# Relu attention rewritten in five steps: turned scores with the maximum put in by a product, sums by ones, folded centring

## Chip, core and metric

One core of one Trainium2 chip runs the whole program, eight stages one after the other. The metric is the device time of one execution in microseconds. The time before is 12321.45 us, the median of 3 runs (12317.96 to 12321.62).

## What is computed

The program is a vision tower over 128 images of 169 tokens with 128 features. Only one stage of it matters here, the relu attention of layer 1 with the layer norm behind it:

```python
SCALE, LN_EPS = 16 ** (-0.5), 0.001
q = relu(x @ Wq + bq) * SCALE
k = relu(x @ Wk + bk)
v = relu(x @ Wv + bv)
scores = einsum('bsd,btd->bst', q, k)
attn = softmax(scores, axis=-1)
ctx = einsum('bst,btd->bsd', attn, v)
out = relu(ctx @ Wo + bo)
mu, var = mean(out), variance(out)          # over the features
y = (out - mu) * rsqrt(var + LN_EPS) * gamma + beta
h = layernorm(h + y)                        # eps 1e-5, no gain
```

There is one head over all 128 features, so the scores of an image are 169 x 169.

## The kernel before

The stage is `relu_attention_stage` (L1842). Activations of all images lie in `H` in SBUF, features on partitions, tokens in columns; H(m) is image m's 169 columns. The five weights are loaded once, ahead of the loop. Nothing is moved by DMA in the loop.

Each engine has a program of its own, written as Python generators. A step yields a number, its place in the turn, and `weave` sorts the steps of up to three images by these numbers into one program per engine. `drive` (L763) makes the turns: turn m holds `prepare` of image m, `heads` of image m-1 and `finish` of image m-2. Each engine runs its turn strictly in the order written, and semaphores hold the dependences between engines. The loop has two turns in its body, since buffers alternate.

- `prepare`: TensorE makes Q and K in one PSUM bank `pp` (L1900), ScalarE puts scale, bias and Relu on both (L1927, L1928), TensorE makes V with tokens on partitions, 128 and 41 of them (L1905, L1906), VectorE adds a bias that is spread over the partitions and takes the maximum with 0 (L1953 to L1957). GpSimd copies H(m) to `hc` for it (L1880).
- `heads` is the class `Heads` (L790) with one head in two groups of 105 and 64 queries. For each group: scores (L852), maximum over keys on VectorE (L951), Exp with that as bias and the sum read out (L922), reciprocal (L987), scaling (L992), two transposes on TensorE (L864, L865) and two copies (L938). Then two products with V (L890, L891) and a ScalarE copy (L1935).
- `finish`: output product (L1916), Relu (L1941), then two norms of the class `Norm` (L699), `ra` and `rz`, both in bank `fa`. A norm is: mean by a product with `avg` (L722), subtraction (L754), square on GpSimd (L731), variance by a product (L725), Ln and Exp (L738, L740), multiplication (L760). `ra` ends with gain and offset on ScalarE (L746), and GpSimd adds H (L1890); `rz` ends in H(m).

The output product of the next image waits for `rz_lnv`, the Ln of the second norm of this one, because both use `fa`:

```python
pe.wait_ge(r["at"], m + 1)
pe.wait_ge(r["rz_lnv"], m)
nc.tensor.matmul(fa[:, 0:NT], w[:, 3, :], at[:, s, :], start=True, stop=True).then_inc(r["wo"], 1)
```

A float32 product is two records in the trace, each with a weight load of its own. "128*41" in a row is rows of the array by columns of the weights.

Of the kernel before, what the change touches and what calls it, by code (L numbers as in the profile page):

```python
# [20 lines left out]
P = 128  # L21
# [677 lines left out]
class Norm:  # L699

    NAMES = ("mean", "xc", "sq", "var", "lnv", "rstd", "xn", "out")

    def __init__(self, c, r, ctx, tag, bank, eps, gain=None, offset=None):
        self.c, self.r, self.tag, self.bank, self.eps, self.gain, self.offset = c, r, tag, bank, eps, gain, offset
        self.xc, self.sq, self.rs = (ctx.enter_context(c.nc.sbuf_tensor(f"{tag}_{n}", [P, c.NT], F32)) for n in ("x", "s", "r"))

    @classmethod  # L710
    def names(cls, *tags):
        return [f"{t}_{n}" for t in tags for n in cls.NAMES]

    def at(self, name):
        return self.r[f"{self.tag}_{name}"]

    def pe(self, m, t, x, waits):
        c, NT = self.c, self.c.NT
        yield t
        for sem, value in waits:  # L720
            c.nc.tensor.wait_ge(sem, value)
        c.nc.tensor.matmul(self.bank[:, 0:NT], c.avg[:, :], x, start=True, stop=True).then_inc(self.at("mean"), 1)  # L722
        yield t + 3
        c.nc.tensor.wait_ge(self.at("sq"), m + 1)
        c.nc.tensor.matmul(self.bank[:, 256:256 + NT], c.avg[:, :], self.sq[:, :], start=True, stop=True).then_inc(self.at("var"), 1)  # L725

    def pool(self, m, t):
        yield t + 2
        self.c.nc.gpsimd.wait_ge(self.at("xc"), m + 1)
        self.c.nc.gpsimd.wait_ge(self.at("var"), m)  # L730
        self.c.nc.gpsimd.tensor_tensor(self.sq[:, :], self.xc[:, :], self.xc[:, :], ALU.mult).then_inc(self.at("sq"), 1)  # L731

    def act(self, m, t, out=None, waits=()):
        act, c = self.c.nc.scalar, self.c
        yield t + 4
        act.wait_ge(self.at("var"), m + 1)
        act.wait_ge(self.at("xn"), m)
        act.activation(self.rs[:, :], self.bank[:, 256:256 + c.NT], ACT.Ln, bias=self.eps).then_inc(self.at("lnv"), 1)  # L738
        act.wait_ge(self.at("lnv"), m + 1)
        act.activation(self.rs[:, :], self.rs[:, :], ACT.Exp, scale=-0.5).then_inc(self.at("rstd"), 1)  # L740
        if self.gain is not None:
            yield t + 6
            act.wait_ge(self.at("xn"), m + 1)
            for sem, value in waits:
                act.wait_ge(sem, value)
            act.activation(out, self.xc[:, :], ACT.Identity, scale=self.gain, bias=self.offset).then_inc(self.at("out"), 1)  # L746

    def dve(self, m, t, x, out=None, waits=()):
        dve, c = self.c.nc.vector, self.c
        yield t + 1  # L750
        dve.wait_ge(self.at("mean"), m + 1)
        if self.gain is not None:
            dve.wait_ge(self.at("out"), m)
        dve.tensor_tensor(self.xc[:, :], x, self.bank[:, 0:c.NT], ALU.subtract).then_inc(self.at("xc"), 1)  # L754
        yield t + 5
        dve.wait_ge(self.at("rstd"), m + 1)
        dve.wait_ge(self.at("sq"), m + 1)
        for sem, value in waits:
            dve.wait_ge(sem, value)
        dve.tensor_tensor(self.xc[:, :] if out is None else out, self.xc[:, :], self.rs[:, :], ALU.mult).then_inc(self.at("xn"), 1)  # L760


# [25 lines left out]


class Heads:  # L790

    LO = 105
    NAMES = ("score", "mx", "exp", "z", "rz", "norm", "turned", "kept")
    BIG = -3.0e38

    def __init__(self, c, ctx, tag, many, top):
        self.c, self.many, self.top = c, many, top
        NT, LO = c.NT, self.LO  # L800
        self.KLO, self.KHI = P, NT - P
        sb = lambda n, s, d=F32: ctx.enter_context(c.nc.sbuf_tensor(f"{tag}_{n}", s, d))
        ps = lambda n, s: ctx.enter_context(c.nc.psum_tensor(f"{tag}_{n}", s, F32))
        if many:
            self.NH = 8
            lo = [(LO, [[(h, 0, LO, 0)] for h in (2 * g, 2 * g + 1)]) for g in range(4)]
            hi = [(P, [[(2 * b, LO, NT, 0), (2 * b + 1, LO, NT, 64)] for b in (2 * g, 2 * g + 1)]) for g in range(2)]
            self.groups = lo + hi
        else:
            self.NH = 1  # L810
            self.groups = [(LO, [[(0, 0, LO, 0)]]), (NT - LO, [[(0, LO, NT, 0)]])]
        self.NG = len(self.groups)
        self.psc = [ps(f"psc{k}", [P, 2, NT]) for k in range(2)]
        self.pt = [ps(f"pt{k}", [P, 2, 256]) for k in range(2)]
        self.po = ps("po", [P, 512])
        self.ex = sb("ex", [P, 2, 2, NT])
        self.mx = sb("mx", [P, 2, 2])
        self.zs = sb("zs", [P, 2, 2])
        self.lo = sb("lo", [P, self.NH, NT])
        self.hi = sb("hi", [self.KHI, self.NH, NT])  # L820
        if top:
            self.m8 = sb("m8", [P, 2, 2, 16])
            self.left = sb("left", [P, 2, 2, NT])
        self.g = Round(c.nc, tag, self.NAMES, self.NG)
        self.o = Round(c.nc, tag + "o", ["pv"], 1)
        self.half = Round(c.nc, tag + "h", ["first"], 2)
        if top:
            self.t = Round(c.nc, tag + "t", ["a", "b", "c", "d", "neg"], 2 * self.NG)

    def close(self):  # L830
        self.g.close()
        self.o.close()
        self.half.close()
        if self.top:
            self.t.close()

    def pe(self, m, s, q, k, v_lo, v_hi, ready, po_free, step=3.0):

        pe, g, c = self.c.nc.tensor, self.g, self.c
        NG = self.NG  # L840

        def scores(n):
            rows, tiles = self.groups[n]
            pe.wait_ge(g["exp"], g.now(m, n) - 2)
            for a, tile in enumerate(tiles):
                if self.many and rows == P and a == 1:

                    last.then_inc(self.half["first"], 1)
                    pe.wait_ge(self.half["first"], m * 2 + (n - 4) + 1)
                for h, q0, q1, p0 in tile:  # L850
                    j = slice(32 * (h // 2), 32 * (h // 2) + 32) if self.many else slice(0, P)
                    last = pe.matmul(self.psc[n % 2][p0:p0 + q1 - q0, a, :], q(j, h % 2, slice(q0, q1)), k[j, :],  # L852
                                     start=True, stop=True)
            last.then_inc(g["score"], 1)

        def turn(n):
            rows, tiles = self.groups[n]
            pe.wait_ge(g["norm"], g.now(m, n))
            pe.wait_ge(g["kept"], g.now(m, n) - 2)
            if rows == 64:  # L860
                apart(c, pe)
            for a in range(len(tiles)):
                x = self.ex[0:rows, n % 2, a, :]
                pe.transpose(self.pt[n % 2][:, 0, a * rows:(a + 1) * rows], x[:, 0:P], c.ident[0:rows, 0:rows])  # L864
                last = pe.transpose(self.pt[n % 2][0:self.KHI, 1, a * rows:(a + 1) * rows], x[:, P:], c.ident[0:rows, 0:rows])  # L865
            last.then_inc(g["turned"], 1)
        yield 0
        for sem, value in ready:
            pe.wait_ge(sem, value)
        scores(0)  # L870
        yield 0.5
        scores(1)
        for n in range(NG):
            if n + 2 < NG:
                yield 2.2 + step * n
                scores(n + 2)
            yield 2.5 + step * n
            turn(n)
        yield 2.51 + step * NG
        pe.wait_ge(g["kept"], g.now(m, NG - 1))  # L880
        for sem, value in po_free:
            pe.wait_ge(sem, value)
        if self.many:
            for k4, (x, keys, v) in enumerate((x, keys, v) for x in range(2) for keys, v in ((self.lo, v_lo), (self.hi, v_hi))):
                for j in range(4):
                    f = slice(32 * j, 32 * j + 32)
                    last = pe.matmul(self.po[f, 0:c.NT], v[:, x * P + 32 * j:x * P + 32 * j + 32], keys[:, 2 * j + x, :],
                                     start=(k4 == 0), stop=(k4 == 3))
# [5 lines left out]
    def act(self, m, s, step=3.0):  # L894
# [11 lines left out]
        def late(n):  # L906
# [3 lines left out]
            if n == 0:  # L910
                act.wait_ge(self.o["pv"], m)
# [29 lines left out]
    def dve(self, m, s, step=3.0):  # L941
# [32 lines left out]
        def scaled(n):  # L974
# [13 lines left out]
            if self.top:  # L988
                return
# [1712 lines left out]
def layout(inputs):  # L2702
# [4 lines left out]
    d = {}  # L2707
# [88 lines left out]
```

## Time and profile before

| what | value |
|---|---|
| median of 3 runs | 12321.45 us |
| profiled execution | 12312.6 us |
| its span | 12310.8 us |
| mean granted TensorE clock | 0.842 |
| TensorE products busy | 8929.6 us (73%) |
| VectorE busy | 7588.9 us (62%) |
| ScalarE busy | 5773.2 us (47%) |
| GpSimd busy | 5359.0 us (44%) |

Busy shares are means over eight stages with different limits, so they say little about one of them. The page's slices, each a fortieth of the span, show where a stage lies; the timeline shows its order of work. A clock of 1.00 means 2.4 GHz and 0.50 means 1.2 GHz; figures between are a mix of the two in time.

### The profile page before, as it was taken

How to read it: one execution, taken by the hardware profiler on the slowest of the kernel's cores; microseconds unless marked ns; L12 is line 12 of the kernel's file. 1: busy time of each engine (PE TensorE's matmuls, PEld its weight loads, DVE VectorE, ACT ScalarE, POOL GpSimd, SP SyncE). 2: the span in 40 equal slices, each digit the busy share in tenths (PEclk: the TensorE clock that was granted, in tenths of full speed). 3: DMA queues.
4: the chain of work that ended last, by engine and by line, in shares of the span. 5: the costliest groups of instructions: out<-in, count | busy, mean ns of one | idle time of the engine just before them, and what ended most of it. 6: DMA issues, size and time to landing. Idle time of an engine off the chain costs nothing. (4 is left out here: it accounts for less than half of the span.)

```text
span 12310.8 us, 221019 instructions
## 1 busy us (share of the span) xinstructions
PE 8929.6 (73%) x62287; PEld 6653.3 (54%) x62287; DVE 7588.9 (62%) x19547; ACT 5773.2 (47%) x14503; POOL 5359.0 (44%) x6317
## 2 busy tenths in 40 slices
PE   6566666666666678888887888888878888853673
PEld 3455555555555456666665555555545555752442
DVE  9788888888888834444445777777733333348513
ACT  1455455455445455555565555555533333432421
POOL 3444444444444412222225888888811111110373
PEclk9788888888888889999999999999956666875686
DMA  2000000000000000000000000000000000100133
GB/s 82 6 3 3 3 3 3 3 3 3 3 3 3 3 13 10 10 10 10 10 10 4 0 0 0 0 0 0 0 1 0 0 0 0 44 36 0 31 55 97
DMA packets 122609, 142.67 MB, mean 12 GB/s; under 512 B 17063, under 2 KB 107687, under 8 KB 122407
## 3 DMA queue, kind: packets, MB, share of 16 engines
q1 hardware_dynamic: 89687, 106.23, 2.8%
q0 software_dynamic: 30976, 24.53, 1.4%
q10 hardware_dynamic: 1872, 11.08, 0.2%
q8 instruction: 28, 0.46, 0.0%
q14 instruction: 46, 0.38, 0.0%
HBM read 84.42 MB, written 57.36 MB: 12 GB/s over the span
## 5 line engine op out<-in xcount | busy, mean ns | idle before, releaser
L671 DVE TENSOR_TENSOR_SCAN mam_dB<-mam_dA,mam_dB 128x1360 f32<-128x1360 f32 x512 | 1623.1, 3190 | 29.6 <-DVE mam_dB L660 29.2
L520 PE MATMUL mam_py<-mam_dA,ident 128*128 128x338 f32 x4096 | 1265.1, 453 | 0.0
L590 ACT ACTIVATE mam_dA<-mam_delta,mam_A 128x338 f32<-128x338 f32 x2048 | 1010.4, 569 | 539.6 <-PE mam_py L520 538.3
L437 POOL TENSOR_TENSOR mam_dA<-mam_dB,mam_brow 128x1014 f32<-128x1014 f32 x256 | 552.6, 2159 | 1341.8 <-DVE mam_dB L671 1306.5
L520 PEld LDWEIGHTS mam_py<-mam_dA,ident 128*128 128x128 f32 x4096 | 736.2, 190 | 322.7 <-issue 28.6
L476 PE MATMUL mam_pa<-mam_u_,mam_wdt 128*128 128x169 f32 x1024 | 335.5, 508 | 701.0 <-DVE mam_u_ L628 701.0
L583 ACT ACTIVATE mam_brow<-mam_pb 128x507 f32<-128x507 f32 x512 | 298.9, 584 | 1084.7 <-PE mam_pb L491 1084.7
L1731 ACT ACTIVATE top_ex<-top_psc,top_nm 128x169 f32<-128x169 f32 (+1 forms) x1408 | 494.7, 398 | 664.5 <-POOL top_nm L1606 664.4
L1808 DVE MAX8 top_m<-top_psc 128x8 f32<-128x169 f32 (+1 forms) x1408 | 413.0, 331 | 622.2 <-POOL top_ex L1620 604.7
L1613 POOL TENSOR_SCALAR top_left<-top_left 128x338 f32<-128x338 f32 (+1 forms) x768 | 763.8, 995 | 61.5 <-DVE top_left L1820 1.4
L1647 PE MATMUL top_psc<-top_kk,top_qb 128*128 128x169 f32 (+1 forms) x2816 | 596.0, 332 | 153.0 <-ACT top_ex L1731 151.6
L476 PEld LDWEIGHTS mam_pa<-mam_u_,mam_wdt 128*128 128x128 f32 x1024 | 280.5, 330 | 750.6 <-DVE mam_u_ L628 750.6
L1620 POOL TENSOR_TENSOR top_ex<-top_ex,top_left 128x338 f32<-128x338 f32 (+1 forms) x768 | 645.5, 840 | 64.1
L682 DVE TENSOR_TENSOR mam_dA<-mam_dB,mam_pb 128x1014 f32<-128x1014 f32 (+1 forms) x512 | 529.8, 1035 | 175.0 <-DVEq L678 95.5
L491 PE MATMUL mam_pb<-mam_bc,mam_pick 96*128 96x169 bf16 x4096 | 473.2, 238 | 144.6 <-DVEq L685 140.9
L660 DVE TENSOR_TENSOR mam_dB<-mam_du,mam_pb 128x1014 f32<-128x1014 f32 (+1 forms) x512 | 527.8, 1031 | 60.7 <-DVE mam_dB L660 57.2
L1647 PEld LDWEIGHTS top_psc<-top_kk,top_qb 128*128 128x128 f32 (+1 forms) x2816 | 410.4, 189 | 277.6 <-ACT top_ex L1731 251.4
L430 POOL TENSOR_TENSOR mam_dB<-mam_du,mam_brow 128x1014 f32<-128x1014 f32 x256 | 549.1, 2167 | 20.6 <-issue 10.5
L491 PEld LDWEIGHTS mam_pb<-mam_bc,mam_pick 96*128 96x128 bf16 x4096 | 335.3, 98 | 313.6 <-DVEq L685 193.7
L1180 POOL TENSOR_SCALAR att_ao<-att_aor,cols 128x169 f32<-128x169 f32 x128 | 62.3, 487 | 979.6 <-DVE att_aor L1456 979.6
L1658 PE MATMUL top_ptl<-ident,top_ex 128*128 128x128 f32 (+1 forms) x1408 | 385.0, 297 | 111.6 <-POOL top_ex L1620 109.6
L444 POOL TENSOR_TENSOR mam_yg<-mam_yd,mam_sres 128x338 f32<-128x338 f32 x128 | 449.0, 3508 | 9.2 <-DVE mam_yd L692 9.2
(487 smaller groups left out, 24674.4 us busy)
## 6 DMA issues: line engine op xcount, KB each, us to landing
tok_xo<-in_xoff SPq DMA_DIRECT2D x64, 196.0 KB, 2.4
moe_table<-gt_rows SPq DMA_DIRECT2D x13, 936.0 KB, 3.7
tok_xb<-in_xbase SPq DMA_DIRECT2D x64, 169.0 KB, 2.3
mamba_out<-mam_mo SPq DMA_DIRECT2D x128, 84.5 KB, 1.8
att_ma<-mamba_out SPq DMA_DIRECT2D x128, 84.5 KB, 1.9
att_mb<-mamba_out SPq DMA_DIRECT2D x128, 84.5 KB, 1.9
moe_acc<-gt_accs SPq DMA_DIRECT2D x13, 832.0 KB, 3.7
ln_x<-moe_acc SPq DMA_DIRECT2D x13, 832.0 KB, 6.4
```

The lines of the kernel that those rows point to most:

```text
L430: nc.gpsimd.tensor_tensor(dB[:, :, n0:n0 + n, 1:LT], across(du[:, s], 2, n), across(brow[:, u, 0:n, :], 1, HALF), ALU.mult).then_inc(aid[" ...
L437: nc.gpsimd.tensor_tensor(dA[:, :, n0:n0 + n, 1:LT], dB[:, :, n0:n0 + n, 1:LT], across(brow[:, u, 0:n, :], 1, HALF), ALU.mult).then_inc(ai ...
L476: last = nc.tensor.matmul(pa[:, h, 0:NT], wdt[:, k, h * P:(h + 1) * P], u_[:, s, k, :], start=(k == 0), stop=(k == HALF - 1))
L491: last = nc.tensor.matmul(pb[q % BANKS][:, a, :], pick[:, first + n0 + a, :], bc3[:, s, :], start=True, stop=True)
L520: last = nc.tensor.matmul(py[:, 0:HALF, :], c.ident[:, :], dA[:, :, n_, 1:LT], start=(n_ == 0), stop=(n_ == S - 1))
L590: nc.scalar.activation(dA[:, :, n, 1:LT], delta[:, s], ACT.Exp, scale=A[:, n:n + 1]).then_inc(das["da"], 1)
L660: nc.vector.tensor_tensor(dB[:, :, n0:n0 + n, 1:LT], across(du[:, s], 2, n), across(pb[k % BANKS][:, 0:n, :], 1, HALF), ALU.mult).then_inc ...
L671: last = nc.vector.tensor_tensor_scan(flat(dB), flat(dA), flat(dB), 0.0, ALU.mult, ALU.add)
L682: nc.vector.tensor_tensor(dA[:, :, n0:n0 + n, 1:LT], dB[:, :, n0:n0 + n, 1:LT], across(pb[(NG + k) % BANKS][:, 0:n, :], 1, HALF), ALU.mult ...
L1613: nc.gpsimd.tensor_scalar(x, x, BIG, None, ALU.is_equal).then_inc(g["mask"], 1)
L1620: nc.gpsimd.tensor_tensor(x, x, left[0:rows, n % RING, 0:w, :], ALU.mult).then_inc(g["norm"], 1)
L1647: last = nc.tensor.matmul(psc[n % RING][0:rows, a * NT:(a + 1) * NT], qb[:, s, r0:r0 + rows], kk[:, s, :], start=True, stop=True)
```

## The change

Only `relu_attention_stage` changes; `Norm` and `Heads` go. The work of an image is spread over five turns by `drive_stages`, which the stages ahead already use. Its parts:

- Scores are made twice. Once with queries on partitions, for the maximum over keys alone; then with keys on partitions (`st`), where the negated maximum of each query is added by a product of the maximum, spread over the columns of the weights, with the identity. One Exp over 338 columns gives the weights already turned; no transposes and no copies.
- The sum of the weights comes from a product with ones, into the same bank as the values; Ln and Exp(-x) make its reciprocal, and one multiplication on VectorE makes `at`.
- The mean is taken away by a product with the centring matrix `cent` = identity - `avg`. The square is on ScalarE. Gain and offset of the first norm are folded into `centg` and a bias `bz`, so that the second centring is two products into one sum, of H and of `aor`.
- V's bias: v is kept as max(xWv, -bv), and bv @ Wo is added to the bias of the output.
- Each step has a bank of its own (`pp`, `pv`, `sc`, `st`, `po`, `fa`, `fr`, `fb`).

The core of the diff, TensorE's program whole and of VectorE's the maximum and `at`:

```diff
+                def steps(m, s, k):
+                    if k == 0:
+                        yield 0.0
+                        pe.wait_ge(r["q"], m)
+                        pe.wait_ge(r["vkept"], m)
+                        nc.tensor.matmul(pp[:, 0:NT], w[:, 0, :], H(m), start=True, stop=True)
+                        nc.tensor.matmul(pv[:, 0:NT], w[:, 1, :], H(m), start=True, stop=True).then_inc(r["qk"], 1)
+                        yield 6.2
+                        pe.wait_ge(r["hc"], m + 1)
+                        pe.wait_ge(r["k"], m + 1)
+                        nc.tensor.matmul(pv[:, NT:NT + P], hc[:, 0:P], w[:, 2, :], start=True, stop=True)
+                        nc.tensor.matmul(pv[0:KHI, NT + P:NT + 2 * P], hc[:, P:], w[:, 2, :], start=True, stop=True).then_inc(r["v"], 1)
+                        yield 10.2
+                        pe.wait_ge(r["q"], m + 1)
+                        pe.wait_ge(r["max"], m)
+                        for x in range(2):
+                            last = nc.tensor.matmul(sc[:, x * NT:x * NT + NT], q[:, s, x * P:x * P + P], k_[:, s, 0:NT], start=True, stop=True)
+                        last.then_inc(r["s"], 1)
+                    if k == 1:
+                        yield 1.9
+                        pe.wait_ge(r["max"], m + 1)
+                        pe.wait_ge(r["ex"], m)
+                        for x in range(2):
+                            to = x * NT
+                            nc.tensor.matmul(st[:, to:to + NT], k_[:, s, x * P:x * P + P], q[:, s, 0:NT], start=True, stop=False)
+                            nc.tensor.matmul(st[:, to:to + P], mx[:, 0:1].to_broadcast([P, P]), c.ident[:, :], start=False, stop=False)
+                            last = nc.tensor.matmul(st[:, to + P:to + NT], mx[0:KHI, 1:2].to_broadcast([KHI, P]), c.ident[0:KHI, 0:KHI],
+                                                    start=False, stop=True)
+                        last.then_inc(r["t"], 1)
+                        yield 7.2
+                        pe.wait_ge(r["ex"], m + 1)
+                        pe.wait_ge(r["vkept"], m + 1)
+                        pe.wait_ge(r["at"], m)
+                        nc.tensor.matmul(po[:, 0:NT], ones[:, :], ex[:, 0, :], start=True, stop=False)
+                        nc.tensor.matmul(po[:, 0:NT], ones[0:KHI, :], ex[0:KHI, 1, :], start=False, stop=True)
+                        nc.tensor.matmul(po[:, 256:256 + NT], v[:, s, 0, :], ex[:, 0, :], start=True, stop=False)
+                        nc.tensor.matmul(po[:, 256:256 + NT], v[0:KHI, s, 1, :], ex[0:KHI, 1, :], start=False, stop=True).then_inc(r["pv"], 1)
+                    if k == 2:
+                        yield 1.2
+                        pe.wait_ge(r["at"], m + 1)
+                        pe.wait_ge(r["rr"], m)
+                        nc.tensor.matmul(fa[:, 0:NT], w[:, 3, :], at[:, :], start=True, stop=True).then_inc(r["wo"], 1)
+                        yield 5.6
+                        pe.wait_ge(r["rr"], m + 1)
+                        pe.wait_ge(r["aor"], m)
+                        nc.tensor.matmul(fr[:, 0:NT], cent[:, :], rr[:, :], start=True, stop=True).then_inc(r["xc"], 1)
+                        yield 11.5
+                        pe.wait_ge(r["sq"], m + 1)
+                        nc.tensor.matmul(fr[:, 256:256 + NT], c.avg[:, :], sq[:, :], start=True, stop=True).then_inc(r["var"], 1)
+                    if k == 3:
+                        yield 4.4
+                        pe.wait_ge(r["aor"], m + 1)
+                        pe.wait_ge(r["hs"], m)
+                        nc.tensor.matmul(fb[:, 0:NT], cent[:, :], H(m), start=True, stop=False)
+                        nc.tensor.matmul(fb[:, 0:NT], centg[:, :], aor[:, :], start=False, stop=True).then_inc(r["zc"], 1)
+                        yield 9.6
+                        pe.wait_ge(r["zsq"], m + 1)
+                        nc.tensor.matmul(fb[:, 256:256 + NT], c.avg[:, :], zsq[:, :], start=True, stop=True).then_inc(r["zvar"], 1)
+                for first in drive_stages(c, steps, STAGES):
+                    with pe.Fori(first, N, 2) as i:
+                        weave(*(steps(i - k, (1 + k) % 2, k) for k in range(STAGES)))
+                        weave(*(steps(i + (1 - k), k % 2, k) for k in range(STAGES)))
...
+                        yield 11.6
+                        dve.wait_ge(r["s"], m + 1)
+                        dve.wait_ge(r["t"], m)
+                        nc.vector.tensor_reduce(mx[:, :], sc[:, 0:2 * NT].rearrange("p (a t) -> p a t", t=NT), AX.X, ALU.max,
+                                                negate=True).then_inc(r["max"], 1)
+                    if k == 1:
+                        yield 12.2
+                        dve.wait_ge(r["rz"], m + 1)
+                        dve.wait_ge(r["wo"], m)
+                        nc.vector.tensor_tensor(at[:, :], po[:, 256:256 + NT], rz[:, :], ALU.mult).then_inc(r["at"], 1)
```

Step k in turn i belongs to image i - k. VectorE's order in a turn is: H of the image four back (0.3), k (1.3), `aor` (2.6), v (7.2), the maximum (11.6), `at` (12.2). ScalarE's is: q (1.3), Relu of the output (2.0), Exp (4.5), both squares (5.7, 6.6), Ln and Exp of the sums (9.8), of the second norm (11.4) and of the first (12.4). GpSimd keeps the copy of H(m) alone.

## Rows read from the trace of the kernel before

**Rows 1.** The page's slices: busy tenths of TensorE and granted clock, 40 slices of the span.

```profile
PE   6566666666666678888887888888878888853673
...
PEclk9788888888888889999999999999956666875686
```

**Rows 2.** Windows of 200 us: length, busy us (records) by engine, granted clock, DMA.

```profile
7400.00:7600.00 200.00, 161.40 (x1203) 115.14 (x1204) 142.31 (x733) 109.48 (x360) 179.53 (x264) 0.99 0.00 0
...
9200.00:9400.00 200.00, 164.07 (x507) 107.00 (x506) 72.86 (x303) 73.38 (x220) 30.67 (x67) 0.62 0.00 0
```

**Rows 3.** Timeline of one turn, all engines: start, us, engine, line, operation.

```profile
9513.90 0.93 PE L1916 MATMUL rel_fa<-rel_at,rel_w 128*128 128x169 f32 x2
...
9515.52 0.93 PE L722 MATMUL rel_fa<-rel_rr,avg 128*128 128x169 f32 x2
...
9517.07 0.58 POOL L731 TENSOR_TENSOR ra_s<-ra_x 128x169 f32<-128x169 f32 x1 [5.62 <-DVE ra_x L754]
...
9519.48 0.53 ACT L746 ACTIVATE rel_ao<-ra_x,cols 128x169 f32<-128x169 f32 x1 [0.40 <-DVE ra_x L760]
...
9520.19 0.54 POOL L1890 TENSOR_TENSOR rel_hs<-H,rel_ao 128x169 f32<-128x169 f32 x1 [2.55 <-ACT rel_ao L746]
...
9520.79 0.93 PE L722 MATMUL rel_fa<-rel_hs,avg 128*128 128x169 f32 x2 [1.62 <-POOL rel_hs L1890]
...
9522.17 0.47 POOL L731 TENSOR_TENSOR rz_s<-rz_x 128x169 f32<-128x169 f32 x1 [1.44 <-DVE rz_x L754]
...
9524.38 0.93 PE L725 MATMUL rel_fa<-rz_s,avg 128*128 128x169 f32 x2
...
9525.35 0.40 ACT L738 ACTIVATE rz_r<-rel_fa,eps 128x169 f32<-128x169 f32 x1 [0.55 <-PE rel_fa L725]
```

**Rows 4.** Windows of 3 us in that turn, columns as in group 2.

```profile
9514.00:9517.00 3.00, 3.00 (x9) 2.17 (x10) 1.40 (x5) 1.58 (x6) 0.00 (x0) 0.50 0.00 0
...
9517.50:9520.50 3.00, 1.06 (x7) 0.53 (x6) 1.40 (x7) 1.97 (x5) 0.45 (x2) 1.00 0.00 0
...
9521.00:9524.00 3.00, 3.00 (x10) 2.05 (x10) 1.17 (x5) 0.00 (x0) 0.80 (x2) 0.50 0.00 0
```

**Rows 5.** Timeline, TensorE at the low clock.

```profile
9504.65 1.33 PE L1900 MATMUL rel_pp<-H,rel_w 128*128 x4
...
9522.66 0.93 PE L890 MATMUL relh_po<-relh_lo,rel_v 128*128 128x169 f32 x2
...
9523.52 0.93 PE L891 MATMUL relh_po<-relh_hi,rel_v 41*128 41x169 f32 x2
```

**Rows 6.** Timeline, TensorE at the high clock, in the two stages ahead.

```profile
7499.97 1.88 PE L1668 MATMUL top_pp<-top_hp,top_wt 128*128 128x169 f32 x12
...
6509.72 0.47 PE L1276 MATMUL att_po<-att_ex,att_ones_hi 128*32 128x169 f32 x8
6510.12 0.56 PE L1296 MATMUL att_fb<-H,att_cent 128*128 x2
6510.52 0.45 PE L1297 MATMUL att_fb<-att_sm,att_cent 128*128 128x169 f32 x2
6510.80 0.45 PE L1298 MATMUL att_fb<-att_gd,att_cent 128*128 128x169 f32 x2
```

**Rows 7.** Instructions by tile: count, duration ns min/median/max, first and last start, forms.

```profile
L1406 DVE TENSOR_REDUCE att_mx<-att_sc x512: 675/683/690, 4355.0 to 6523.9; 128x3 f32<-128x507 f32 x171
...
L951 DVE TENSOR_REDUCE relh_mx<-relh_psc x256: 324/326/334, 8981.9 to 10495.9; 105x1 f32<-105x169 f32 x128
...
L1450 DVE TENSOR_TENSOR att_at<-att_po,att_rz x128: 324/324/336, 4377.4 to 6540.8; 128x169 f32<-128x169 f32 x128
```

**Rows 8.** The stage's first product and last operation, and the output product by tile.

```profile
8976.33 1.47 PE L1900 MATMUL rel_pp<-H,rel_w 128*128 128x169 f32 x4 [19.07 <-PEq L1869]
...
10515.50 0.33 DVE L760 TENSOR_TENSOR H<-rz_x,rz_r 128x169 f32<-128x169 f32 x1 [2.39 <-ACT rz_r L740]
...
L1916 PE MATMUL rel_fa<-rel_at,rel_w x256: 488/499/649, 8989.5 to 10505.6; 128*128 128x169 f32 x128
```

More of the change, by code:

```diff
@@ L696, in mamba_stage @@
             x.close()
[L699 to L760, printed above, removed]
@@ L1865, in _ @@
             def _(sp):
-                for k, (t, n) in enumerate((*((w[:, q, :], "w3" + "qkvo"[q]) for q in range(4)), (bvb[:, :], "bv3"))):
+                for k, (t, n) in enumerate((*((w[:, x, :], "w3" + "qkvo"[x]) for x in range(4)), (bvb[:, :], "bv3"))):
                     sp.dma_start(t, c.dram[n]).then_inc(r["w"], 16)
                     sp.wait_ge(r["w"], 32 + 16 * k)
-        with nc.Block() as block:
+            @block.gpsimd
+            def _(pool):
+                nc.gpsimd.memset(ones[:, :], 1.0)
+                nc.gpsimd.memset(q[:, :, :], 0.0)
+                nc.gpsimd.memset(k_[:, :, :], 0.0)
             @block.vector
             def _(dve):
+                nc.vector.tensor_tensor(cent[:, :], c.ident[:, :], c.avg[:, :], ALU.subtract)
                 nc.vector.tensor_scalar(bq[:, :], c.col("q3_b"), SCALE, None, ALU.mult)
-        STEP = 3.2
+        with nc.Block() as block:
+            @block.tensor
+            def _(pe):
+                nc.tensor.matmul(pp[:, 0:1], w[:, 3, :], c.col("v3_b"), start=True, stop=True).then_inc(pre["ob"], 1)
+                nc.tensor.matmul(pv[:, 0:1], cent[:, :], c.col("b3"), start=True, stop=True).then_inc(pre["zb"], 1)
+            @block.vector
+            def _(dve):
+                nc.vector.tensor_scalar(centg[:, :], cent[:, :], c.col("g3"), None, ALU.mult)
+                nc.vector.tensor_scalar(bvb[:, :], bvb[:, :], -1.0, None, ALU.mult)
+                dve.wait_ge(pre["ob"], 2)
+                nc.vector.tensor_tensor(bo[:, :], pp[:, 0:1], c.col("o3_b"), ALU.add)
+                dve.wait_ge(pre["zb"], 2)
+                nc.vector.tensor_copy(bz[:, :], pv[:, 0:1])
         with nc.Block() as block:
@@ L1894, in _ @@
             @block.tensor
             def _(pe):
-                def prepare(m, s):
-                    yield 1.36
-                    pe.wait_ge(r["vb"], m)
-                    for q in range(2):
-                        last = nc.tensor.matmul(pp[:, q * 256:q * 256 + NT], w[:, q, :], H(m), start=True, stop=True)
-                    last.then_inc(r["qk"], 1)
-                    yield 8.4
-                    pe.wait_ge(r["qkept"], m + 1)
-                    pe.wait_ge(r["hc"], m + 1)
-                    nc.tensor.matmul(pp[:, 0:P], hc[:, 0:P], w[:, 2, :], start=True, stop=True)
-                    nc.tensor.matmul(pp[0:NT - P, P:2 * P], hc[:, P:], w[:, 2, :], start=True, stop=True).then_inc(r["v"], 1)
@@ L1908, in heads @@
-                def heads(m, s):
-                    yield from heads_.pe(m, s, lambda j, x, rows: qk[j, s, 0, rows], qk[:, s, 1, :], v[:, s, 0, :],
-                                         v[0:NT - P, s, 1, :], [(r["qkept"], m + 1), (r["vkept"], m + 1)], [(r["at"], m)], STEP)
-                def finish(m, s):
-                    yield 0
-                    pe.wait_ge(r["at"], m + 1)
-                    pe.wait_ge(r["rz_lnv"], m)
-                    nc.tensor.matmul(fa[:, 0:NT], w[:, 3, :], at[:, s, :], start=True, stop=True).then_inc(r["wo"], 1)
-                    yield from ra.pe(m, 0.86, rr[:, :], [(r["r"], m + 1)])
-                    yield from rz.pe(m, 7, hs[:, :], [(r["hs"], m + 1)])
@@ L1919, in _, with steps @@
-                drive(c, pe, prepare, heads, finish)
+                def steps(m, s, k):
+                    if k == 0:
+                        yield 0.0
+                        pe.wait_ge(r["q"], m)
[53 more added lines that the diff above has]
+                        nc.tensor.matmul(fb[:, 256:256 + NT], c.avg[:, :], zsq[:, :], start=True, stop=True).then_inc(r["zvar"], 1)
@@ L1921, in _ @@
+                for first in drive_stages(c, steps, STAGES):
+                    with pe.Fori(first, N, 2) as i:
+                        weave(*(steps(i - k, (1 + k) % 2, k) for k in range(STAGES)))
+                        weave(*(steps(i + (1 - k), k % 2, k) for k in range(STAGES)))
             @block.scalar
             def _(act):
-                def prepare(m, s):
-                    yield 3.8
-                    act.wait_ge(r["qk"], m + 1)
-                    old(act, heads_.g["score"], (m - 1) * heads_.NG)
-                    nc.scalar.activation(qk[:, s, 0, :], pp[:, 0:NT], ACT.Relu, scale=SCALE, bias=bq[:, :])
-                    nc.scalar.activation(qk[:, s, 1, :], pp[:, 256:256 + NT], ACT.Relu, bias=c.col("k3_b")).then_inc(r["qkept"], 1)
@@ L1944, in _ @@
                 nc.scalar.preload_act_table_set(LN_SETS)
-                drive(c, act, prepare, heads, finish)
+                for first in drive_stages(c, steps, STAGES):
+                    with act.Fori(first, N, 2) as i:
+                        weave(*(steps(i - k, (1 + k) % 2, k) for k in range(STAGES)))
+                        weave(*(steps(i + (1 - k), k % 2, k) for k in range(STAGES)))
             @block.vector
             def _(dve):
-                def prepare(m, s):
-                    yield 9.4
-                    dve.wait_ge(r["v"], m + 1)
-                    old(dve, heads_.o["pv"], m - 1)
-                    nc.vector.tensor_tensor(v[:, s, 0, :], pp[:, 0:P], bvb[:, :], ALU.add)
-                    nc.vector.tensor_tensor(v[0:NT - P, s, 1, :], pp[0:NT - P, P:2 * P], bvb[0:NT - P, :], ALU.add).then_inc(r["vb"], 1)
-                    dve.wait_ge(r["vb"], m + 1)
-                    nc.vector.tensor_scalar(v[:, s, 0, :], v[:, s, 0, :], 0.0, None, ALU.max)
-                    nc.vector.tensor_scalar(v[0:NT - P, s, 1, :], v[0:NT - P, s, 1, :], 0.0, None, ALU.max).then_inc(r["vkept"], 1)
@@ L1970, in experts_stage @@
+                for first in drive_stages(c, steps, STAGES):
+                    with dve.Fori(first, N, 2) as i:
+                        weave(*(steps(i - k, (1 + k) % 2, k) for k in range(STAGES)))
+                        weave(*(steps(i + (1 - k), k % 2, k) for k in range(STAGES)))
+        for x in (r, pre):
+            x.close()
 def experts_stage(c, out):
```

326 lines of the change are left out of this document (79 added, 247 removed).

## Prediction

> **What bounds the kernel now.** The order of reading: the slices of the page to find the stage, the windows to see which engine fills it and at what clock, then the timeline of one turn to see what closes the loop. The relu stage is about slices 30 to 34 of 40, where TensorE shows 8 tenths busy and the clock about 6 tenths [rows 1]. It starts with the first product at 8976.33 and ends with the last H at 10515.50 + 0.33, so it lasts 1539.5 us, an eighth of the span; the change touches nothing else [rows 8]. In its middle TensorE is busy 164 of 200 us at a granted clock of 0.62; the stage ahead of it is busy 161 of 200 at 0.99 [rows 2]. So the busy share doesn't say that the array is full: at 1.2 GHz each product takes twice as long, and the same figure hides half as much work. L1916 comes once an image; from its first to its last start 127 turns pass in 1516 us, 11.94 us a turn [rows 8].
>
> What closes the turn is in the timeline [rows 3]. Image m's two norms run one behind the other inside one turn through one bank, `fa`: L1916 at 13.90, mean product L722 at 15.52, square on GpSimd at 17.07, gain and offset on ScalarE at 19.48, sum on GpSimd at 20.19, second mean product at 20.79, second square at 22.17, second variance product at 24.38, its Ln at 25.35 (all less 9500). The next L1916 waits for `rz_lnv`, that Ln. Within it TensorE sits empty for 1.62 us waiting for `rel_hs`, and the second variance product stands behind L890 and L891 in program order. This is a latency chain at low clock, not a throughput limit: doubling the array's speed without breaking the chain would help only partly.
>
> The granted clock follows what TensorE does [rows 4]: 9514 to 9517 is dense and still 1.2 GHz, then the clock rises just as the sparse stretch comes (1.06 of 3 us busy, 2.4 GHz), and it is low again in the next dense stretch. The chip gives the high clock where it is no use.
>
> **The change, part by part.** Per image it takes away the four turning transposes, two scalings and four copies of them on VectorE, both reciprocals, the ScalarE copy of the output, both norm subtractions, both squares and the sum on GpSimd (one copy is left there), and one bias add of V with its wait. It adds turned scores with the maximum put in by a product, the sum of the weights by ones, Ln and Exp of it, a wider reduction, and centring products. Products a turn go from 13 (and 4 transposes) to 22: of 169 columns 2 Q/K, 2 S, 2 turned, 4 sums and values, 1 output, 1 centring, 1 variance, 2 centring of H and aor, 1 variance, which is 16; of 128 columns 2 for V and 2 for the maximum; of 41 columns 2 for the rest of the maximum. Each is two records, so 44.
>
> Price at 2.4 GHz [rows 6]: L1668 does 12 records of one shape in 1.88, the last of about 0.31, so 0.143 a record; L1297 to L1298 is 0.28 a product. I take 0.285. By columns 128 are 0.22, up to 0.26 if the weight load sets it; I take 0.25, the upper half, as that load is longer relative to the stream. 41 columns lie between their stream, 0.07, and a full product, 0.28; I take 0.25, since two loads of 128 columns don't get shorter. A change of tile shape costs more: L1276 (8 records, 32 columns of weights) starts at 9.72, its last stream ends about 10.02 (0.47 less about 0.17 of draining), L1296 of the full shape starts at 10.12 and needs 0.40 to the next start instead of 0.28. That is 0.10 + 0.12, so 0.23 with rounding. The low level shows the same: products of one shape come at (1.33 - 0.49) / 3 = 0.28 a record, 0.56 a product, but L890 to L891 (41 rows) and L891 to L725 take 0.86 each, 0.30 more [rows 3, 5].
>
> In the new order (Q/K; output of m-2; turned scores of m-1; centring of m-3; centring of m-2; V; sums and values; variance; scores; variance) the shape changes 10 times: four around the two 41-row maximum products, two around V's 41 columns, four around the 41-row products of ones and V. The sum: 16 x 0.285 = 4.56; 4 x 0.25 = 1.0; 2 x 0.25 = 0.5; 10 x 0.23 = 2.3; together 8.36 us of TensorE a turn. If only the load and not the gap counted at each change (0.12) it would be 7.3; if each of them cost the low level's 0.30, 9.1.
>
> The Trainium skill (TensorE: Matmul & The Clock Gate, Part 3, The mechanism) says that a weight load overlaps products in flight only when their row groups differ. All but four of the 22 products use all rows, so by it nearly every load would be exposed; that is rival C below. L1668's 12 records at 0.143, all on full rows with different weights, speak against it [rows 6].
>
> Other engines: ScalarE has ten operations on 169 columns at L738's 0.40 or less and an Exp of 338 at under twice that, at most 4.8 us [rows 3]. VectorE has six operations on tiles of up to 169 columns at about L1450's 0.324 and one maximum, some 2.5 us [rows 7]. GpSimd has one copy. None comes near 8.4. The reduction of 2 x 169 lies between L951's 0.326 (169) and L1406's 0.683 (507), by columns 0.50 [rows 7].
>
> New wait: the output product (`wo`) waits for `at` of the turn before. `at` stands on VectorE behind the new maximum, which waits for the scores. From the end of the score streams: 0.17 draining, 0.06 to start, 0.50 reduction, 0.324 `at`, 0.06 to release, 1.11 us. Over it lie a variance product and the next Q/K, 3 x 0.285 = 0.86. So TensorE stands 0.25 each turn, and a product that starts cold has its own load of 0.12 exposed: 0.37. Behind the waiting `wo` on TensorE are all turned scores, and ScalarE's Exp waits for these. Everything else is a turn or several products away: turned scores need the maximum, ready 0.3 before `at`; zc needs aor, some 1.6 us ahead of it; sums need the Exp, about 1 us ahead; variances have squares 2 us earlier. Bounds: nothing, if the reduction is quick and the variance slower; 1.23, if var and Q/K gave no cover.
>
> So a full turn is 8.36 + 0.37 = 8.7 us. Five stages make 132 turns, 124 of them full; the 8 at the ends, partly filled, I put at 5.5 (between nothing and a full turn): 124 x 8.7 + 44 = 1123 us. The preparation (five loads one after the other, then a new block with two small products) adds some 3 us; two sets of semaphores fewer to open and close take about as much away; I count nothing, 5 either way. The stage goes from 1539.5 to 1123, 416 us less. Profiled execution: 12312.6 (span 12310.8 and 1.8 around it) gives 11896; the median of the three is 12321.45, 8.9 more, and I predict on it: 11905 us. Start-up turns at low clock are within the 44.
>
> The clock is the condition. With the turn above there is no hole over about 0.4 us in TensorE's program, where the stretch before a fall had 1.6 us and more [rows 3, 4]; the stage ahead holds 0.99 with 19% of idle time cut into small pieces [rows 2]. At the start the clock is low, but full-size products without a hole are just what stood ahead of each rise. The same page's Part 4 says that a product in transpose mode doesn't count as activity for the clock; the four that go would then only help, and no run here separates them.
>
> **Rivals.** A: the clock stays at 1.2 GHz. For it: the stage now shows 0.62 at 82% busy, and five of the new products use 41 rows or columns. Against it: the holes go. Price: 16 x 0.56 + 4 x 0.43 + 0.5 + 10 x 0.29 = 14.1 a turn, 124 x 14.1 + 64 = 1812, 273 more than now: 12594, slower. It decides from 11.9 us a turn up, when over half of the turns run low. Chance 5%.
> B: the clock oscillates, a quarter of the time low: turn 0.25 x 14.1 + 0.75 x 8.7 = 10.1, stage about 1296, time 12078. Chance 8%.
> C: loads exposed throughout: streams 4.56 + 0.88 + 0.14, 44 loads of 0.12 are 5.3, 10 gaps of 0.11 are 1.1, stall 0.3: 12.3 a turn, stage 1585, time 12367, slightly slower. Chance 2%.
> D: the change of shape is dearer or waits pile up (the wo wait at 1.23): turn 9.5, stage 1222, time 12004. Chance 20%.
> E: it is cheaper: 7.3 and no stall, stage 945, time 11727. Chance 15%.
> That the change doesn't do what it says: the norms could still close a loop. They can't, since each of their steps has a turn's distance to the next in program order; a loop over two turns would need 17 us of latency for one buffer.
>
> **How the numbers follow.** Forecast 11905 with 50%; D 20%, E 15%, B 8%, A 5%, C 2%. The range goes from near E to near B: 11750 to 12060. What a measurement can tell is 0.2%, 25 us. Faster is everything but A and C: 0.93; same 0.01; slower 0.06.
>
> **What would show it.** The granted clock between 9100 and 9900 at 0.95 or more, and TensorE busy over 90%: right; near 0.6: A. Starts of the output product 8.7 us apart. A hole of about 0.3 us ahead of that product, ended by `at` on VectorE. Gaps of 0.1 and then 0.4 from start to start at each 41-row product. No wait of TensorE on GpSimd. The forecast fails if the clock falls in every turn, if the 41-row products cost twice as much as the 0.25 and the two changes booked for each, or if the loop's end costs TensorE time that the present trace hides under its waits.

## Result and the profile after

The changed kernel takes 11809.94 us, the median of 3 runs (11803.83 to 11810.31), against 12321.45: a ratio of 0.9583, 95% interval 0.9568 to 0.9598. That is 511.5 us less; 416 were forecast. The profiled execution's span is 11802.1 us, 508.7 less than before.

The page's slices for TensorE and its clock; [rows 1] are the same lines before.

```profile
PE   6566666666666658888888788888888999844663
...
PEclk9788888888888879999999999999999999965796
```

The relu stage lies in slices 31 to 34, and its clock has gone from 6 to 9 tenths. Windows of 200 us, columns as in [rows 2]:

```profile
7400.00:7600.00 200.00, 161.10 (x1197) 114.62 (x1195) 141.88 (x731) 110.45 (x363) 179.21 (x264) 0.99 0.00 0
9200.00:9400.00 200.00, 199.28 (x1112) 158.06 (x1111) 52.25 (x177) 96.54 (x277) 8.24 (x25) 1.00 0.00 0
```

In the relu stage TensorE is busy 199.2 of 200 us at 2.4 GHz; the stage ahead is as it was. The ends of the stage and V's product by tile, as in [rows 8]:

```profile
8980.82 0.91 PE L1629 MATMUL rel_pp<-H,rel_w 128*128 128x169 f32 x2 [0.65 <-PEq L1595]
```

```profile
10008.23 0.39 DVE L1769 SCALAR_TENSOR_TENSOR H<-rel_fb,rel_small,rel_zrs 128x169 f32<-128x169 f32 x1 [3.17 <-ACT rel_zrs L1731]
```

```profile
L1634 PE MATMUL rel_pv<-rel_w,rel_hc x256: 272/275/553, 8982.9 to 9989.1; 128*128 128x128 f32 x128
```

The stage lasts 10008.62 - 8980.82 = 1027.8 us, 511.7 less than 1539.5. That is the whole gain; 3 us went the other way in the stages around it. The stage starts 4.5 us later than before (8980.82 against 8976.33), and 4.3 of these are there already when the stage ahead, which the change doesn't touch, ends: its last H starts at 8962.44, before at 8958.12. V's product gives the turn: (9989.1 - 8982.9) / 127 = 7.92 us, against 11.94 by the output product before. The output product gives 7.92 here too.

TensorE's timeline of one turn, from the variance product to the next turn's two Q/K products:

```profile
9508.31 0.45 PE L1672 MATMUL rel_fr<-rel_sq,avg 128*128 128x169 f32 x2
9508.59 0.45 PE L1629 MATMUL rel_pp<-H,rel_w 128*128 x2
9508.88 0.45 PE L1630 MATMUL rel_pv<-H,rel_w 128*128 x2
9509.31 0.56 PE L1665 MATMUL rel_fa<-rel_at,rel_w 128*128 128x169 f32 x2
9509.70 0.45 PE L1648 MATMUL rel_st<-rel_q,rel_k 128*128 128x169 f32 x2
9509.99 0.38 PE L1649 MATMUL rel_st<-ident,rel_mx 128*128 128x128 f32 x2
9510.31 0.41 PE L1650 MATMUL rel_st<-ident,rel_mx 41*128 41x41 f32 x2
9510.65 0.55 PE L1648 MATMUL rel_st<-rel_q,rel_k 128*128 128x169 f32 x2
...
9512.97 0.41 PE L1635 MATMUL rel_pv<-rel_w,rel_hc 128*41 128x128 f32 x2
9513.32 0.55 PE L1657 MATMUL rel_po<-rel_ex,rel_ones 128*128 128x169 f32 x2
9513.80 0.55 PE L1658 MATMUL rel_po<-rel_ex,rel_ones 41*128 41x169 f32 x2
9514.28 0.55 PE L1659 MATMUL rel_po<-rel_ex,rel_v 128*128 128x169 f32 x2
9514.77 0.55 PE L1660 MATMUL rel_po<-rel_ex,rel_v 41*128 41x169 f32 x2
9515.25 0.55 PE L1681 MATMUL rel_fb<-rel_zsq,avg 128*128 128x169 f32 x2
...
9516.21 0.45 PE L1672 MATMUL rel_fr<-rel_sq,avg 128*128 128x169 f32 x2
```

Starts are 0.285 apart where neighbours have one shape (8.31, 8.59, 8.88), and 0.48 at each of the four products of 128 and 41 rows by turns (13.32, 13.80, 14.28, 14.77; all less 9500). The weight loads (PEld) of that turn show the difference:

```profile
9509.56 0.33 PEld L1648 LDWEIGHTS rel_st<-rel_q,rel_k 128*128 128x128 f32 x2
...
9513.80 0.29 PEld L1658 LDWEIGHTS rel_po<-rel_ex,rel_ones 41*128 41x128 f32 x2 [0.19 <-issue]
9514.28 0.30 PEld L1659 LDWEIGHTS rel_po<-rel_ex,rel_v 128*128 128x128 f32 x2 [0.19 <-issue]
```

Behind a neighbour of its own shape a load starts 0.14 us ahead of its product (9.56 against 9.70). Where the shape changes it starts together with its product (13.80 and 14.28), after 0.19 us in which nothing is loaded.

From K's product (L1630) to the output product it takes 0.43, in the other turn of the loop 0.50, where 0.285 would do: the forecast wait. VectorE in the same turn shows its cause, the maximum ahead of `at`:

```profile
9508.51 0.51 DVE L1754 TENSOR_REDUCE rel_mx<-rel_sc 128x2 f32<-128x338 f32 x1 [2.51 <-PE rel_sc L1640]
9508.93 0.33 DVE L1760 TENSOR_TENSOR rel_at<-rel_po,rel_rz 128x169 f32<-128x169 f32 x1
```

And waits between 9100 and 9900 us. The list has no wait of TensorE for GpSimd any more; `at` is the only operand that it waits for:

```profile
POOL rel_hc L1616 <- PE rel_pv L1635: 768.6, 101, 7.6
DVE rel_v L1749 <- PE rel_pv L1635: 339.3, 101, 3.4
...
PEld rel_fa L1665 <- DVE rel_at L1760: 12.1, 50, 0.2
```

### The profile page after: what moved, and what is told of

The parts are those of the page before. It is cut to its first block and busy times, and to the rows that moved or that the text cites. A ratio compares the mean times of both kernels' runs of the same rounds, so it can differ in the third digit from the quotient of the medians.

```text
span 11802.1 us, 221279 instructions
## 1 busy us (share of the span) xinstructions
PE 8689.5 (74%) x64083; PEld 6648.4 (56%) x64083; DVE 7302.2 (62%) x18144; ACT 5708.4 (48%) x14247; POOL 5159.7 (44%) x5936
## 5 line engine op out<-in xcount | busy, mean ns | idle before, releaser
L1616 POOL COPY rel_hc<-H 128x169 f32 (+1 forms) x128 | 42.2, 330 | 969.1 <-PE rel_pv L1635 959.5
```

## Experiments

Times are medians, and ratios are to runs of the kernel before on the same chip: 12316 us in the set of e1 to e4, 12322 in that of e5 to e8, 12323 in that of e9 and e10. The turn is read as above, from V's product, first start to last, by 127. All of the kernels compute the whole of the reference.

**e1, the clock alone.** Before, with six idle products, whose results nothing reads, into a bank `fill` of their own:

```diff
                     yield from ra.pe(m, 0.86, rr[:, :], [(r["r"], m + 1)])
+                    yield 6.9
+                    for _ in range(6):
+                        nc.tensor.matmul(fill[:, 0:NT], c.avg[:, :], w[:, 0:2, :].rearrange("p a b -> p (a b)")[:, 0:NT], start=True, stop=True)
```

> The kernel before, with six products of 169 columns into a bank that nothing reads, put on TensorE into its 1.6 us hole ahead of the second mean product; the work is otherwise the same. If the low clock was a large part of the old turn (theory: the holes cost the clock), the granted clock in the relu stage goes from 0.61 to over 0.9 and the five products on the norms' chain take 0.55 instead of 0.93 each, so the turn falls from 11.94 us by about 1.9 to 10.0: about 12080 us in all. Rival (the old turn is a chain in which the clock hardly matters, or the clock stays low): six products at 0.56 are 3.4 us in a hole of 1.6, the turn grows to 13 or 14: 12500 us or more.

Measured: 11965.7 us, ratio 0.9716 (0.9700 to 0.9733), 350 us less, for added work. The turn is 9.18 us. A window of it, and the filling in its timeline:

```profile
9300.00:9500.00 200.00, 167.39 (x912) 121.67 (x912) 94.71 (x396) 94.26 (x286) 39.13 (x87) 1.00 0.00 0
```

```profile
9508.76 1.99 PE L1920 MATMUL rel_fill<-rel_w,avg 128*128 128x169 f32 x12
...
9510.58 0.45 PE L722 MATMUL rel_fa<-rel_hs,avg 128*128 128x169 f32 x2
```

The granted clock is 1.00 instead of 0.62. The gain a turn, 2.76 us, is more than the forecast 1.9: besides five products on the chain (0.93 to 0.55) the two products with V stand ahead of the second variance product, and these go from 0.86 to 0.48 each, another 0.76. These make 2.7. Even so the filling ends after GpSimd's sum is ready.

**e8, three idle products.** e1 with

```diff
-                    for _ in range(6):
+                    for _ in range(3):
```

> The kernel before with three idle products in TensorE's hole instead of six. If the high clock holds with them, the turn is shorter than with six (9.18 us), since with six the second mean product stood 0.9 us behind the filling: 8.5 to 8.9 us, about 11900 us. If three are too few, the clock falls at times and the turn is between 9.2 and 11.9 us: 12000 to 12300 us.

Measured: 11954.1 us, ratio 0.9700 (0.9684 to 0.9716), turn 9.05 us at a clock of 1.00. The window shows the clock:

```profile
9200.00:9400.00 200.00, 157.11 (x798) 105.21 (x797) 95.40 (x399) 95.79 (x290) 40.31 (x89) 1.00 0.00 0
```

Three suffice for the clock. The forecast of 8.5 to 8.9 us and about 11900 us was missed, because its premise was wrong: the second mean product didn't stand 0.9 us behind the filling. In a turn of e1 it starts 0.41 us after GpSimd's sum ends, in one of e8 0.06 us after it, and then it takes 0.55 instead of 0.45 us, its load starting together with it. That left 0.13 us a turn. Even at 2.4 GHz the two norms' loop holds the turn at 9.

**e2, the spreading alone.** Before, second norm in a turn and bank of its own, so four turns an image, all products and transposes kept:

```diff
-        rz = Norm(c, r, ctx, "rz", fa, c.eps[:, 0:1])
+        rz = Norm(c, r, ctx, "rz", fb, c.eps[:, 0:1])
...
-                    pe.wait_ge(r["rz_lnv"], m)
+                    pe.wait_ge(r["ra_xc"], m)
...
-                    yield from rz.pe(m, 7, hs[:, :], [(r["hs"], m + 1)])
-                drive(c, pe, prepare, heads, finish)
+                def last(m, s):
+                    yield from rz.pe(m, 1.5, hs[:, :], [(r["hs"], m + 1), (r["rz_xc"], m)])
+                spread(pe, prepare, heads, finish, last)
```

> The kernel before with one part of the change alone: its second norm in a turn of its own (four turns an image, bank of its own), with all its old products, transposes and GpSimd steps. Theory: the loop of the two norms was what closed the turn, so spreading alone gives much of the gain; TensorE's 13 products and 4 transposes then cost about 5.5 us at 2.4 GHz or 10 at 1.2 GHz, and the scores-maximum-Exp-scaling-transposes-copies chain inside one turn becomes the next limit at 8 to 9 us: 11850 to 11950 us. Rival 1 (the rewriting of the scores is what counts): the turn stays above 10.5 us, over 12130. Rival 2 (spreading is all): the turn is at or below 8.0 us, 11810 or less.

Measured: 11703.0 us, ratio 0.9504 (0.9488 to 0.9520), turn 7.13 us. This is rival 2 and beyond. The median is 107 us lower than that of the whole change; each against the kernel before in its own set, the gain is 612.9 and 511.5 us, so some 100 us more. A window, and its waits between 9100 and 9700 us (84 turns):

```profile
9300.00:9500.00 200.00, 170.25 (x839) 111.73 (x839) 128.78 (x505) 114.27 (x364) 48.91 (x112) 0.98 0.00 0
```

```profile
PEld relh_psc L854 <- issue: 78.5, 168, 0.8
...
PE relh_psc L854 <- DVE rel_v L1973: 40.5, 84, 0.5
PEld relh_pt L866 <- DVE relh_ex L994: 40.3, 80, 0.6
...
PEld rel_fa L722 <- ACT rel_rr L1955: 35.1, 84, 0.5
```

The clock rises here too (0.98) without any rewriting, and with the four transposes, which e1 and e8 keep as well. TensorE now waits a little in several places, 15% in all. The rewriting of scores, sums and norms, as it stands in the change and with its fifth turn, has cost 0.79 us a turn on top of the spreading, not gained. Which part of it costs how much no run separates, beyond what e3 to e7 show.

**e4 and e5, no changes of shape.** e5 makes the products of 41 rows full, with zeros in the other rows of `ones_hi` and `v`; e4 also V's product of 41 columns (the last pair of lines is e4's alone):

```diff
-                            last = nc.tensor.matmul(st[:, to + P:to + NT], mx[0:KHI, 1:2].to_broadcast([KHI, P]), c.ident[0:KHI, 0:KHI],
+                            last = nc.tensor.matmul(st[:, to + P:to + NT], mx[:, 1:2].to_broadcast([P, P]), c.ident[:, 0:KHI],
...
-                        nc.tensor.matmul(po[:, 0:NT], ones[0:KHI, :], ex[0:KHI, 1, :], start=False, stop=True)
+                        nc.tensor.matmul(po[:, 0:NT], ones_hi[:, :], ex[:, 1, :], start=False, stop=True)
...
-                        nc.tensor.matmul(pv[0:KHI, NT + P:NT + 2 * P], hc[:, P:], w[:, 2, :], start=True, stop=True).then_inc(r["v"], 1)
+                        nc.tensor.matmul(pv[:, NT + P:NT + 2 * P], hc[:, P:], w[:, 2, :], start=True, stop=True).then_inc(r["v"], 1)
```

> The changed kernel with all products of 41 rows or 41 columns of weights made full (zeros in the other rows or columns), so that no change of tile shape is left; the number of columns streamed is the same. Theory (a change of shape costs the gap and its own exposed load, about 0.2 us, ten times a turn): the turn falls from 7.95 by about 1.6 to 6.3 or 6.4 us, 11610 us. Rival (the 41-row products are slow for another reason, or a weight load is exposed anyway): the turn stays within 0.2 of 7.95, 11785 to 11830 us. A second rival: VectorE's maximum and the wait of the output product take over at about 7.2 us, 11710 us.

> The changed kernel with only the four 41-row products a turn made full (both maximum rests, ones and V); V's 41 columns stay. In the trace of the changed kernel each change of shape adds about 0.195 us (0.48 from start to start where a product of one shape takes 0.285). Theory (each change is paid apart): eight of ten changes go, 1.55 us a turn, and two of V's remain: 6.55 us a turn, 11635 us. Rival (only the columns, that is the output side, matter): within 0.1 us of 7.92, 11800 us.

Measured: e5 11628.1 us, ratio 0.9436 (0.9420 to 0.9452), turn 6.52; e4 11584.8 us, ratio 0.9407 (0.9391 to 0.9422), turn 6.20. Eight changes gone are 1.40 us, the last two, on the column side, 0.32: 0.175 and 0.16 each. It isn't one price for all: the timelines of after and e5 give 0.195 for each of the four changes around the products of ones and V, and 0.15 for each of the four around the rests of the maximum. The rivals fall. TensorE in e4:

```profile
9501.61 0.38 PE L1653 MATMUL rel_st<-ident,rel_mx 128*128 128x128 f32 x2
9501.83 0.31 PE L1654 MATMUL rel_st<-ident,rel_mx 128*128 128x41 f32 x2
9501.97 0.53 PE L1652 MATMUL rel_st<-rel_q,rel_k 128*128 128x169 f32 x2
...
9504.09 0.45 PE L1661 MATMUL rel_po<-rel_ex,rel_ones 128*128 128x169 f32 x2
9504.38 0.45 PE L1662 MATMUL rel_po<-rel_ex,rel_ones_hi 128*128 128x169 f32 x2
9504.67 0.45 PE L1663 MATMUL rel_po<-rel_ex,rel_v 128*128 128x169 f32 x2
9504.96 0.45 PE L1664 MATMUL rel_po<-rel_ex,rel_v 128*128 128x169 f32 x2
```

The four products of sums and values now start 0.29 apart, not 0.48; 128 columns cost 0.22 and 41 columns 0.14. After a stream as short as that the next product needs 0.37, 0.085 more than otherwise. So a product of 41 columns and what it adds to the next come to 0.225, as much as one of 128 columns. That the next one's load is covered only in part would explain it, and is not shown apart.

**e6, same shapes, other order.** Products of 41 rows put next to each other (accumulation flags adapted), six changes instead of ten:

```diff
...
                         nc.tensor.matmul(po[:, 0:NT], ones[:, :], ex[:, 0, :], start=True, stop=False)
-                        nc.tensor.matmul(po[:, 0:NT], ones[0:KHI, :], ex[0:KHI, 1, :], start=False, stop=True)
-                        nc.tensor.matmul(po[:, 256:256 + NT], v[:, s, 0, :], ex[:, 0, :], start=True, stop=False)
+                        nc.tensor.matmul(po[:, 256:256 + NT], v[:, s, 0, :], ex[:, 0, :], start=False, stop=False)
+                        nc.tensor.matmul(po[:, 0:NT], ones[0:KHI, :], ex[0:KHI, 1, :], start=False, stop=False)
```

> The changed kernel with the same products, shapes and columns, but those of 41 rows next to each other: both maximum rests behind each other, ones and V of 128 rows and then ones and V of 41 rows. Changes of shape go from ten to six. Theory (a change between neighbours costs, not the 41 rows themselves): 4 x 0.195 = 0.8 us less, 7.1 us a turn, 11705 us. Rival (a 41-row product is slow in itself): the turn stays at 7.9, 11800 us.

Measured: 11713.6 us, ratio 0.9507 (0.9491 to 0.9523), turn 7.22: 0.70 less for four changes, 0.175 each. So it is the change between neighbours that costs, not the 41 rows.

**e3, the output product moved.** On TensorE:

```diff
-                        yield 1.2
+                        yield 2.0
                         pe.wait_ge(r["at"], m + 1)
```

> The changed kernel with the output product moved behind the turned scores in TensorE's program (one number, 1.2 to 2.0). Theory (the turn is TensorE's own work plus the stall ahead of the output product): the stall and the load exposed behind it, 0.25 to 0.3 us of the 7.95 us turn, go: 7.7 us, 11775 us. Rival (the stall is only where slack of a latency loop shows, and it will turn up at another product): the turn stays at 7.95, 11810 us.

Measured: 11800.7 us, ratio 0.9583 (0.9567 to 0.9599), the same as the change's, turn 7.90: nothing gained, the rival holds. TensorE:

```profile
9502.94 0.56 PE L1665 MATMUL rel_fa<-rel_at,rel_w 128*128 128x169 f32 x2
9503.33 0.45 PE L1677 MATMUL rel_fb<-H,rel_cent 128*128 x2
9503.62 0.45 PE L1678 MATMUL rel_fb<-rel_aor,rel_centg 128*128 128x169 f32 x2
9504.06 0.56 PE L1669 MATMUL rel_fr<-rel_rr,rel_cent 128*128 128x169 f32 x2
```

The wait for `at` is gone, but the centring product of the first norm (L1669) now stands 0.44 behind its neighbour: it waits for the Relu, which waits for the output product.

**e7, `at` ahead of the maximum.** On VectorE:

```diff
-                        yield 12.2
+                        yield 11.5
                         dve.wait_ge(r["rz"], m + 1)
```

> The changed kernel with the multiplication that makes the attention output put ahead of the maximum in VectorE's program (12.2 to 11.5); its operand is ready 0.24 us before the maximum can start. Theory (the output product waits because its operand stands behind the 0.51 us maximum; the wait is not a longer loop): the wait and the load exposed behind it, 0.25 us together, go and nothing replaces them, since the turned scores need the maximum only 0.3 us later than it is then ready: 7.67 us a turn, 11770 us. Rival (as with the output product moved: another wait takes its place): 7.9 us, 11800 us.

Measured: 11767.2 us, ratio 0.9552 (0.9536 to 0.9567), turn 7.63: 0.29 less. VectorE:

```profile
9505.97 0.34 DVE L1760 TENSOR_TENSOR rel_at<-rel_po,rel_rz 128x169 f32<-128x169 f32 x1 [2.17 <-ACT rel_rz L1705]
...
9506.31 0.51 DVE L1754 TENSOR_REDUCE rel_mx<-rel_sc 128x2 f32<-128x338 f32 x1
```

`at` now runs while the scores are still being made (L1640, 9505.53 to 9506.27). The wait was one of order on VectorE, as forecast, and it goes when that order changes, not TensorE's.

**e9, both.** The diff of e4 with that of e7.

> Both edits that helped, on the changed kernel: every product full (no change of shape) and the attention output multiplied ahead of the maximum. Theory (TensorE's own work is all that is left): 6.20 us of the padded one less the 0.25 of the wait: 5.95 us a turn, 11555 us. Rival (with TensorE this short, the maximum is late for the turned scores and the gain is lost again): 6.2 us, 11585 us or more.

Measured: 11552.9 us, ratio 0.9375 (0.9359 to 0.9391), turn 5.92. TensorE has no hole left, and the output product starts 0.28 after its neighbour. A window and the timeline:

```profile
9100.00:9700.00 600.00, 600.00 (x4453) 600.00 (x4452) 219.67 (x710) 367.68 (x1115) 33.52 (x101) 1.00 0.00 0
...
9503.88 0.45 PE L1634 MATMUL rel_pv<-H,rel_w 128*128 x2
9504.16 0.45 PE L1669 MATMUL rel_fa<-rel_at,rel_w 128*128 128x169 f32 x2
9504.45 0.45 PE L1652 MATMUL rel_st<-rel_q,rel_k 128*128 128x169 f32 x2
```

The sum closes: 16 x 0.287 + 4 x 0.22 + 2 x 0.14 + 2 x 0.085 (what follows 41 columns) = 5.92. This is the fastest kernel of the study, 257 us under the change.

**e10, the spread kernel made full.** e2 with V's 41 columns and the 41 rows of the product with V padded in the same way, zeros ahead of the stage:

```diff
-                    nc.tensor.matmul(pp[0:NT - P, P:2 * P], hc[:, P:], w[:, 2, :], start=True, stop=True).then_inc(r["v"], 1)
+                    nc.tensor.matmul(pp[:, P:2 * P], hc[:, P:], w[:, 2, :], start=True, stop=True).then_inc(r["v"], 1)
...
-                                         v[0:NT - P, s, 1, :], [(r["qkept"], m + 1), (r["vkept"], m + 1)], [(r["at"], m)], STEP)
+                                         v[:, s, 1, :], [(r["qkept"], m + 1), (r["vkept"], m + 1)], [(r["at"], m)], STEP)
```

> The old products with the second norm in a turn of its own (7.13 us a turn), and in addition V's 41 columns and the 41 rows of the product with V made full. If TensorE bounds that kernel, four changes go, 0.8 us: 6.3 us a turn, 11600 us. If its chain of scores, maximum, Exp, scaling, transposes and copies inside one turn bounds it (TensorE stands idle 15% of the time in it), at most half of this is gained: 6.8 to 7.1 us, 11660 to 11700 us.

Measured: 11682.8 us, ratio 0.9479 (0.9463 to 0.9495), turn 6.91: 0.22 for four changes. TensorE in it stands idle:

```profile
9500.17 0.45 PE L893 MATMUL relh_po<-relh_hi,rel_v 128*128 128x169 f32 x2
9501.44 0.53 PE L854 MATMUL relh_psc<-rel_qk 128*105 128x169 f32 x2 [0.82 <-DVE rel_v L1981]
9501.81 0.45 PE L1936 MATMUL rel_fa<-rel_at,rel_w 128*128 128x169 f32 x2
```

The scores wait 0.82 us for V's last step on VectorE. The second forecast held: here the old chain inside the turn is the limit. Once both are padded, the new products win: e4 has 6.20 against 6.91. VectorE's order was improved only in the new kernel (e9, 5.92); whether another order would shorten the old chain as well wasn't tried.

## Why the prediction was right

The direction, the place, the clock and the new bound were right; the time lies in the range, 95 us below the forecast.

- The clock: 1.00 in the middle of the stage, so rivals A and B fall. Its share wasn't forecast: I called the old stage a chain that more speed would help only partly. e1 takes 2.76 us off a turn by the clock alone, against the change's 4.02, so much of the gain was to be had without breaking the chain. The two can't be told apart cleanly: the chain's holes cost the clock, and at the low clock the chain is longer.
- TensorE as the bound: busy 199.2 of 200. The mis-sized term is its 8.36 us. The change of shape was put at 0.23 from one place, gap and load added; it is 0.17 on average by e4, e5 and e6, which over ten changes is 0.6. It also comes in one piece, 0.48 from start to start, not as 0.1 and then 0.4. Products of 128 columns cost 0.22, not 0.25, 0.12 in all: the stream's own figure was right, and no run shows the 0.26 of the load that raised it. Products of 41 columns were put at 0.25 and come to 0.225 with what they add to the next (e4), so 0.05 for the two.
- The wait for `at`: 0.37 forecast with its exposed load; e7 takes away 0.29. The terms are 0.6 + 0.12 + 0.05 + 0.08 = 0.85; 16 products at 0.287 instead of 0.285 give 0.03 back, which leaves the 0.8 between 8.73 and 7.92. All of the larger errors lie on the same side, so nothing large cancelled: the turn was forecast too high by a tenth, which over the whole program is the 95 us.
- The ends: 1027.8 - 124 x 7.92 = 46 us for eight turns, 44 forecast.
- Rival C, the Trainium skill's rule on row groups (TensorE: Matmul & The Clock Gate, Part 3, The mechanism), falls: the products of e9 all use the full rows, and their loads hide, 0.287 a product. The same section lets a load run ahead in a second case too, when it goes to the background weight buffer, and the prediction left that out. What the trace shows is that running ahead ends where the shape changes (load and product both at 9513.80). D falls; E went further than the result. That two steps kept a turn apart can't close a loop held as well.

What the forecast didn't ask is which part of the change earns the gain. e2 says: the spreading, all of it and some 100 us more.

## What to carry to other kernels

Where TensorE is busy and its clock low, look for holes before counting products: a few idle products in the hole (e8) show in one run what the clock is worth. Take a rewriting that adds products apart from the one that breaks the loop, and run each alone. Once TensorE is the bound, count changes of tile shape between neighbours, and fill the short tiles up with zeros or put them together; and look on the slower engine for an operation that is ready early but queued behind one that is late.

## What wasn't expected

Three idle products of 0.29 us a turn, under 1 us, keep the clock at 1.00 in a kernel that ran at 0.62 without them. A change of tile shape costs 0.15 to 0.2 us at 2.4 GHz, whether rows or columns change; at each of them the next weight load starts together with its product instead of ahead of it. Filling 41 rows up to 128 costs nothing here: the stream has the same columns, and the products start 0.29 us apart like any other.
